# Channel attention: output squares summed by other engines, last outputs in other tiles, small operations and one load in another order

**Profiler page.** How to read it: one execution, slowest core, us unless ns; L and a number is a source line. 1 busy time by engine, 2 the same in 40 slices (tenths; PEclk the granted TensorE clock), 3 DMA queues, 4 the chain that set the end, 5 groups by cost and what they waited for, 6 DMA issues and landing times.

```text
span 666.7 us, 10990 instructions
## 1 busy us (share of the span) xinstructions
PE 617.3 (93%) x4084; PEld 328.5 (49%) x4084; DVE 478.6 (72%) x527; ACT 433.1 (65%) x940; POOL 97.8 (15%) x97
## 2 busy tenths in 40 slices
PE   2897899999999989999999999999999999998962
PEld 1632556555555345455556345455556355675210
DVE  2674488687957669649996669549886569398586
ACT  1446385958584956859594866859494876766661
POOL 3000020302030502122020312022020310000040
PEclk9679899999999999999999999999999999999995
DMA  9427886769648686379858565378538455674175
GB/s 200 68 47 156 172 191 159 148 148 190 151 94 174 133 205 163 85 194 209 212 120 203 103 163 165 87 195 214 141 85 212 94 131 159 168 209 110 28 187 145
DMA packets 86428, 100.33 MB, mean 150 GB/s; under 512 B 13604, under 2 KB 63336, under 8 KB 86376
## 3 DMA queue, kind: packets, MB, share of 16 engines
q1 hardware_dynamic: 85680, 99.19, 63.6%
q10 hardware_dynamic: 696, 0.45, 0.3%
HBM read 35.11 MB, written 12.58 MB: 72 GB/s over the span
## 4 chain that ended last, share of the span: by engine, by line
PE 76%; DVE 10%; ACT 5%; issue 3%; DMA 2%; SPq 2%; POOL 0%; ACTq 0%; DVEq 0%; POOLq 0%
PE slot L1129 23%; PE slot L1144 20%; PE stat L1111 7%; PE slot L1158 6%; PE slot L1187 6%; PE gs L1170 5%; PE slot L1123 3%; PE slot L1191 3%; DMA qkT<-in_L_conv_wv_dram 2%; DVE z L831 1%; SPq L361 1%; DVE vt L831 1%; DVE xs L831 1%; ACT Yq L597 1%; PE slot L1064 1%
## 5 line engine op out<-in xcount | busy, mean ns | idle before, releaser
L1144 PE MATMUL slot<-P,wdw 128*64 128x256 f32 x1536 | 178.8, 387 | 3.0 <-issue 3.0
L1129 PE MATMUL slot<-z,wT 64*128 64x512 f32 x768 | 178.9, 604 | 1.1 <-DVE z L823 0.7
L831 DVE SCALAR_TENSOR_TENSOR vt<-Yv,dw_v,vt 128x1024 f32<-128x1024 f32 x120 | 168.6, 1405 | 1.8
L1144 PEld LDWEIGHTS slot<-P,wdw 128*64 128x64 f32 x1536 | 108.6, 138 | 72.8 <-issue 24.2
L666 ACT ACTIVATE acc<-slot 128x1024 f32<-128x1024 f32 x48 | 49.3, 1026 | 102.2 <-PE slot L1144 102.2
L1129 PEld LDWEIGHTS slot<-z,wT 64*128 64x128 f32 x768 | 70.6, 187 | 84.8 <-issue 82.0
L831 DVE SCALAR_TENSOR_TENSOR vs<-Yv,dw_v,vs 128x1024 f32<-128x1024 f32 x56 | 71.6, 1278 | 10.6 <-ACT Yv L626 10.6
L472 POOL TENSOR_TENSOR gsum<-z 128x512 f32<-128x512 f32 x13 | 27.5, 2112 | 308.2 <-ACT z L531 308.2
L637 ACT ACTIVATE acc<-acc 128x256 f32<-128x256 f32 x168 | 68.0, 426 | 0.0
L597 ACT ACTIVATE Yq<-slot,bias 128x512 f32<-128x512 f32 x96 | 60.8, 693 | 0.0
L1158 PEld LDWEIGHTS slot<-ident,acc 128*128 128x128 f32 x384 | 41.9, 141 | 23.2 <-issue 22.1
(11 more groups left out here) (176 smaller groups left out, 661.7 us busy)
## 6 DMA issues: line engine op xcount, KB each, us to landing
P<-Yq SPq DMA_DIRECT2D x384, 132.0 KB, 3.2
z<-in_x_dram SPq DMA_DIRECT2D x30, 384.0 KB, 5.7
xr<-in_x_dram SPq DMA_DIRECT2D x26, 384.0 KB, 7.1
xs<-in_x_dram SPq DMA_DIRECT2D x24, 384.0 KB, 5.7
out_dram<-xr SPq DMA_DIRECT2D x24, 384.0 KB, 5.9
qkT<-in_x_dram SPq DMA_DIRECT2D x4, 384.0 KB, 6.5
out_dram<-qkT SPq DMA_DIRECT2D x4, 384.0 KB, 4.2
xr<-in_x_dram SPq DMA_DIRECT2D x6, 128.0 KB, 11.1
```

Source lines behind the costliest of these rows:

```text
L831: nc.vector.scalar_tensor_tensor(out=o, in0=src, scalar=wcol, in1=o, op0=ALU.mult, op1=ALU.add).then_inc(done if n == ROUNDS else step, 1)
L1129: last = nc.tensor.matmul(dst[:, HN * j:HN * j + HN], wT[half(j), g, 128 * t:128 * t + 128], zb[half(j), g, :], start=(g == 0), stop=(g == ...
L1144: last = nc.tensor.matmul(dst[64 * i:64 * i + 64, PX * p:PX * p + PX], wdw[:, NG * t + g, dd, :], P3[:, t, g, :].rearrange("p (a e) -> p a ...
```

**Timings so far.**

- median of 3 runs: 668.9 us (667.9 to 669.7)
- profiled execution, its own time: 668.42 us
- span of the profile: 666.7 us
- TensorE (PE) busy: 617.3 us (93%)
- VectorE (DVE) busy: 478.6 us (72%)
- ScalarE (ACT) busy: 433.1 us (65%)
- GpSimd (POOL) busy: 97.8 us (15%)
- chain that ended last, by engine: PE 76%, DVE 10%, ACT 5%
- TensorE's clock granted, mean: 0.97 of full

**Reference program.**

```python
B, C, H, W = (4, 192, 64, 64); n_heads = 8; d = C // n_heads; L = H * W
def _L0_conv_ref(x, wq, wk, wv, dwq, dwk, dwv, scale, ln1_w, ln1_b, ln2_w, ln2_b):
    x_norm = _layernorm_c(x, ln1_w, ln1_b)
    q = _dwconv3x3(_conv1x1(x_norm, wq), dwq)     # k and v in the same way
    ...
    q = q / jnp.maximum(jnp.linalg.norm(q, axis=-1, keepdims=True), EPS_NORM)   # k too
    attn = jax.nn.softmax(jnp.einsum('bndl,bnel->bnde', q, k) * scale[None], axis=-1)
    out = jnp.einsum('bnde,bnel->bndl', attn, v).reshape(B, C, H, W)
    return _layernorm_c(out, ln2_w, ln2_b)
...
x = x + _L0_conv_ref(_gn(x), ...)                 # _gn: group norm over 32 groups
```

**Modification.** Six edits. (1) In the order strings `o0@10` stands in step 15 ahead of `d2`, the two outputs behind it move up, and `ovar@10` stands in step 16. (2) The last pair of chunks (14, 15) fills the slots in another arrangement: the middle slot holds the last group of both chunks; each chunk has its own sum of squares, all on VectorE. (3) The sums of squares of chunks 12 to 15 leave GpSimd for VectorE, and the variances of chunks 10 and 11 are made from two parts: two matmuls into one tile, the second on the squares of the third group. (4) VectorE waits for copies by a semaphore of their own, and ScalarE squares ahead of copying for the third group from chunk 10 on. (5) The first stages of group norm (1 to 3) stand ahead of the statistics and the first taps, and stages 4 and 5 at rounds 2 and 4. (6) The DMA queue loads the statistics chunk 6 behind the first replications of chunk 0. The small tile `dk` has memory of its own.

```diff
@@ -69,9 +69,9 @@
     CH - 2: "d0 d1 T0 d2 T1 T2",
-    CH - 1: "d0 gram@14 d1 T0 d2 T1 T2 gram",
-    CH: "n o0@10 rk o1@10 at o2@10",
-    CH + 1: "o0@12 ovar@10 o1@12 ovar@11 o2@12 o0@14 ovar@12 o1@14 ovar@13 o2@14 ovar@14 ovar@15",
+    CH - 1: "d0 gram@14 d1 T0 o0@10 d2 T1 T2 gram",
+    CH: "n o1@10 rk o2@10 at ovar@10",
+    CH + 1: "o0@12 ovar@11 o1@12 o2@12 o0@14 ovar@12 o1@14 ovar@13 o2@14 ovar@14 ovar@15",
 }
@@ -186,7 +186,7 @@
         rstd2 = sb("rstd2", [128, HN])
-        dk = osq[0:32, 1, 0:384].rearrange("p (u c) -> p u c", u=12)
+        dk = sb("dk", [32, 12, 32])
@@ -220,7 +220,7 @@
         xr_late = [sem(f"xr_late{i}") for i in range(4)];
-        o_mm = sem("o_mm"); o_done = sem("o_done"); ow_last = sem("ow_last"); x3_in = [sem(f"x3_in{g}") for g in range(3)]; osum_half = sem("osum_half"); osum_done = sem("osum_done"); ovar_done = sem("ovar_done")
+        o_mm = sem("o_mm"); o_done = sem("o_done"); o_copied = sem("o_copied"); sq_half = sem("sq_half"); x3_in = [sem(f"x3_in{g}") for g in range(3)]; osum_half = sem("osum_half"); osum_done = sem("osum_done"); ovar_done = sem("ovar_done")
         ln2_step = sem("ln2_step"); r2_done = sem("r2_done"); fin_done = sem("fin_done")
@@ -238,6 +238,13 @@
             return late_sq[:, (q - LATE_OUT) // 2, g] if q >= LATE_OUT else osq[:, min(g, 1)]
+        def last_banks(g):
+            return (((0, 0), (0, 1)), ((0, 2), (1, 2)), ((1, 0), (1, 1)))[g]
+        def last_square(i, g):
+            return late_sq[:, 1, 0:G3].rearrange("p a (i n) -> p i a n", i=2)[:, i, g]
@@ -288,6 +295,10 @@
             what, n, c = RING[at]
+            if what == "o" and c == CH - 6 and n == 2:
+                return o_copied, 1
+            if what == "o" and c == LATE_OUT and n == 2:
+                return o_copied, 2
             return {"o": (o_done, out_n(c, n)), "d": (devac_done, c * NQ + n + 1),
@@ -380,13 +391,15 @@
                         replicate(e, t, EARLY if e % 4 < 3 else EARLY + LATE)
+                    if t == NQ - 1 and d == -1:
+                        load_stats(6)
                     if t == 0 and d >= 0 and stats_of(d + 1):
                         replicate(e, t, LATE)
-                if d < 0:
+                if d in (-3, -1):
                     load_stats(stats_of(d + 1))
@@ -484,10 +497,6 @@
                     sum_out(d - 4)
-            sum_out(LATE_OUT)
-            pool.wait_ge(o_done, out_n(CH - 2, 1))
-            late = square_of(CH - 2, 0)
-            nc.gpsimd.tensor_tensor(late, late, square_of(CH - 2, 1), ALU.add).then_inc(osum_half, 1)
@@ -643,10 +652,15 @@
                     act.wait_ge(fin_done, q)
-                if q == CH - 2 and g == 2:
+                if q == CH - 2:
+                    last_evacuate(g, ps)
+                    return
+                if g == 2 and q >= CH - 6:
+                    if q < LATE_OUT:
+                        act.wait_ge(osum_half, q // 2 + 1)
                     nc.scalar.activation(square_of(q, g), ps[:, :], ACT.Square).then_inc(o_done, 1)
                     nc.scalar.activation(out_pair(q)[:, :, g], ps[:, :].rearrange("p (i n) -> p i n", i=2), ACT.Copy,
-                                         scale=vec[:, g, 2:3]).then_inc(ow_last, 1)
+                                         scale=vec[:, g, 2:3]).then_inc(o_copied, 1)
                     return
@@ -655,6 +669,17 @@
                 nc.scalar.activation(square_of(q, g), ps[:, :], ACT.Square).then_inc(o_done, 1)
+            def last_evacuate(g, ps):
+                banks = last_banks(g)
+                for n, (i, gg) in enumerate(banks):
+                    last = nc.scalar.activation(last_square(i, gg), ps[:, HN * n:HN * n + HN], ACT.Square)
+                last.then_inc(o_done, 1)
+                for n, (i, gg) in enumerate(banks):
+                    last = nc.scalar.activation(out_pair(CH - 2)[:, i, gg], ps[:, HN * n:HN * n + HN], ACT.Copy,
+                                                scale=vec[:, gg, 2:3])
+                last.then_inc(o_copied, 1)
@@ -864,10 +889,17 @@
+            def copied(q):
+                if q < CH - 6:
+                    dve.wait_ge(o_done, out_n(q - q % 2, 2))
+                else:
+                    dve.wait_ge(o_copied, {10: 1, 11: 1, 12: 2, 13: 2, 14: 4, 15: 5}[q])
             def scale_output(q):
                 dve.wait_ge(r2_done, q + 1)
-                dve.wait_ge(o_done, out_n(q - q % 2, 2))
+                copied(q)
                 nc.vector.tensor_tensor(ob, ob, spread(factor), ALU.mult).then_inc(fin_half, 1)
@@ -906,6 +939,14 @@
+            def add_last_squares(i):
+                dve.wait_ge(o_done, out_n(CH - 2, 1 + i))
+                first = last_square(i, 0)
+                nc.vector.tensor_tensor(first, first, last_square(i, 1), ALU.add).then_inc(sq_half, 1)
+                dve.wait_ge(sq_half, i + 1)
+                nc.vector.tensor_tensor(first, first, last_square(i, 2), ALU.add).then_inc(osum_done, 1)
             def softmax(b, stage):
@@ -915,11 +956,9 @@
                     dve.wait_ge(rn_done, b + 1)
-                    if b > 0:
-                        dve.wait_ge(osum_done, min(2 * b, 5))
                     col = rn[:, :].rearrange("p (u o) -> p u o", o=1).to_broadcast([32, 12, 32])
                     eye = ident[0:32, 0:32].rearrange("p (o c) -> p o c", o=1).to_broadcast([32, 12, 32])
-                    nc.vector.tensor_tensor(dk, col, eye, ALU.mult).then_inc(dk_done, 1)
+                    nc.vector.tensor_tensor(dk[:, :, :], col, eye, ALU.mult).then_inc(dk_done, 1)
                 elif stage == 3:
@@ -1005,23 +1044,21 @@
                         sum_squares(d + 2)
+                    if gn:
+                        for stage in range(1, 4):
+                            group_norm((d + 3) // 4, stage)
                     if stats_of(d):
                     group_norm((d + 4) // 4, 0)
-                if gn:
-                    group_norm((d + 3) // 4, 1)
                 if not soft:
                 for n in range(1, ROUNDS + 1):
-                    if gn:
-                        if n in (1, 2):
-                            group_norm((d + 3) // 4, n + 1)
-                        if n in (4, 5):
-                            group_norm((d + 3) // 4, n)
+                    if gn and n in (2, 4):
+                        group_norm((d + 3) // 4, 3 + n // 2)
                     if d == CH - 1 and n == ROUNDS:
@@ -1032,16 +1069,21 @@
                     center(d + 3)
-            for stage in range(1, 8):
+            for stage in range(1, 6):
                 softmax(B - 1, stage)
-            for g in (1, 2):
-                add_squares(CH - 6, g)
-            for q in range(CH - 6, CH - 3):
-                finish(q)
+            add_squares(CH - 6, 1)
+            for stage in range(6, 8):
+                softmax(B - 1, stage)
+            finish(CH - 6)
+            add_squares(LATE_OUT, 1)
+            scale_output(CH - 5)
+            add_squares(LATE_OUT, 2)
+            add_residual(CH - 5)
+            finish(CH - 4)
             scale_output(CH - 3)
-            add_squares(CH - 2, 2)
+            add_last_squares(0)
             add_residual(CH - 3)
-            dve.wait_ge(ow_last, 1)
+            add_last_squares(1)
             finish(CH - 2)
@@ -1109,6 +1151,17 @@
                 nc.tensor.matmul(stat[:, :], mean_bd[:, :], src, start=True, stop=True).then_inc(done, 1)
+            def sum_in_two_parts(tok):
+                c = tok[2]
+                free = stat_free(tok)
+                pe.wait_ge(free[0], free[1])
+                pe.wait_ge(osum_half, c // 2 + 1)
+                pe.wait_ge(o_done, out_n(CH - 6, 2))
+                cols = slice(HN * (c % 2), HN * (c % 2) + HN)
+                nc.tensor.matmul(stat[:, :], mean_bd[:, :], square_of(CH - 6, 0)[:, cols], start=True, stop=False)
+                nc.tensor.matmul(stat[:, :], mean_bd[:, :], square_of(CH - 6, 2)[:, cols], start=False, stop=True).then_inc(ovar_done, 1)
@@ -1181,6 +1234,9 @@
                 dst, v_split = slot_of(tok), vs_of(q // 2)
+                if q == CH - 2:
+                    last_output(g, dst, v_split, b)
+                    return
                 for i in range(2):
@@ -1193,6 +1249,21 @@
+            def last_output(g, dst, v_split, b):
+                for n, (i, gg) in enumerate(last_banks(g)):
+                    cols = slice(64 * gg, 64 * gg + 64)
+                    for j in range(2):
+                        nc.tensor.matmul(dst[half(j), HN * n:HN * n + HN], attn_t[:, b, cols],
+                                         vt_of(CH - 2 + i)[:, HN * j:HN * j + HN],
+                                         start=True, stop=False, tile_position=(0, 64 * j), skip_group_check=True)
+                for n, (i, gg) in enumerate(last_banks(g)):
+                    cols = slice(64 * gg, 64 * gg + 64)
+                    for j in range(2):
```

(11 more changed lines are left out.)

**Forecast.** TensorE was taken to set the time up to the last chunk, then a chain through softmax, copies, variances and VectorE's final operations. Gains of 6.4, 4.6 and 1.1 us, 12.1 off 668.9, less a microsecond's allowance, gave 657.8 us (654.8 to 662.5).

**After the run.** The edit saved 1.5% of the run time.

The kernel after takes 658.93 us (median of 4, 656.84 to 659.73) against 668.61 us before; the ratio is 0.9849 with a 95% interval of 0.9822 to 0.9876, so 9.7 us less. The profiled execution is the longest of the four, 659.73 us with a span of 658.0 us, 8.7 us under the span before.

What follows compares the result with a forecast made beforehand.

Steps and rivals of the forecast that it cites:

- the largest term: Group norm steps: small operations ahead of statistics and taps remove TensorE's waits and the slower matmuls behind, 6.4 us in all.
- two of its three terms: Gains of 4.6 us at the first replications of chunk 0 and 1.1 us net in the tail; the third was group norm.
- a microsecond for stalls that would open elsewhere: Anywhere in the kernel: a microsecond and more of the summed gain allowed for shorter stalls opening elsewhere.
- The start: First depthwise matmuls of chunk 0: moving the statistics load removes a 2.98 us wait and the lower clock, 4.6 us.
- the net: Tail: moved output tile loses 2.1 us, the last part starts 3.2 us earlier, so 1.1 us gained.
- VectorE's added work: Behind the last norm matmul: VectorE gets 1.2 us more of additions, but its operations no longer stretch beside GpSimd's.
- The strongest way to slower: Tail 5 us longer from moved tile and VectorE's sums, removed waits returning for replications or stores: 671 us; slower, chance 0.02.

**Why the prediction was right, and where a step was off.**

The prediction said 657.8 us (654.8 to 662.5), faster; measured were 658.93 us against 668.61. The direction, the range and the largest term held; the sum said 12.1 us and 9.7 came, because two of its three terms were too large. That 658.93 lies so near to 657.8 is in part luck: the prediction took off a microsecond for stalls that would open elsewhere. No new wait of TensorE opened between 66 and 600 us, and that microsecond covered part of what the two terms had too much.

**The main cause: VectorE's small operations of group norm, moved ahead of its large ones.** In steps 1, 5 and 9, TensorE's order holds two tiny matmuls of group norm that share one PSUM tile with the variances, and TensorE takes its matmuls in that order. Before, the variance matmul stood 3.17 us in step 5 and 1.40 us in step 9, until VectorE had come through two taps, and in step 5 through statistics too, to a reduction of 0.15 us; in step 5 what followed ran slower (1.54 us for 1.12, 4.87 for 3.67). The prediction put this term at 6.4 us. The edit alone took the kernel from 668.5 to 661.75 us: 6.7 us by the medians, 5.9 by the ratio of 0.9912 (0.9892 to 0.9931, so 4.6 to 7.2 us). The mechanism was only half told, though: I named the first reduction. With that reduction alone moved (and the subtraction behind it) the kernel took 669.06 us, no gain: the second small matmul then waited 3.10 us in step 5 for stages 2 and 3, two operations of 0.16 us that still stood behind the taps and the normalisation. It is the whole chain of small operations in front that pays, up to the one that the second matmul waits for.

**The start: right mechanism, term too large.** The first replications of chunk 0 waited in the DMA queue behind a load; with the load behind them TensorE's wait of 2.98 us at the first depthwise tile is gone. The prediction added 1.7 us for the lower clock behind that wait, 4.6 us in all. That is a mis-sized term: with the load moved alone the kernel took 664.68 us, 3.2 us less by the ratio (2.1 to 4.3 by its interval) and 3.8 by the medians. A slow stretch that costs about 1.65 us comes between 64 and 79 us in all eight traces: on the depthwise tiles (8.81 us for 7.13) when it falls behind the wait, on the last convolutions (3.95 to 4.54 us for 2.85) when it falls ahead. The granted clock shows it in the kernel before as 0.93 and 0.73 of full between 70 and 80 us, in the kernel after as 0.66 between 65 and 70, so a part of the time at 1.2 GHz instead of 2.4. In both it comes after stretches in which TensorE had waited, 1.97 us among them. Removing the wait did not remove the slow stretch, which only came earlier; I had read one trace and put the slow tile down to the gap in front of it. What sets its place is open: with the load unmoved it came ahead of the wait in two traces and behind it in two.

**The last steps: the net was put at 1.1 us and is nil.** The cost of the output tile moved into the last chunk was put at 2.1 us and is 2.1 to 2.2. Behind it the last operations were to start 3.2 us earlier, because the waits of 2.03 us for GpSimd and most of 3.55 us for VectorE would go; this part got 2.6 us shorter (55.6 to 53.0), although a tile of 2.9 us had left it. With the edits of the last steps alone the kernel took 668.48 us (ratio 1.0005, 0.9995 to 1.0016), and with group norm and the load alone, the last steps as before, 658.89 us, the same as the whole change.

Of what I had counted as gains, GpSimd's additions are gone, and VectorE's scaling operation and its three residual operations, which had taken 3.23 and 3.97 us beside GpSimd, take 1.75 and 2.07. The Trainium skill, "SBUF — State Buffer", section "SBUF: two separate sides", says that a VectorE operation with two SBUF inputs and a GpSimd operation that reads SBUF lock each other out of a shared port pair, whichever starts second; the trace agrees: GpSimd's addition, which had started first, ended at 635.21 us, and VectorE's operation 1.61 us behind that, where it takes 1.75 us by itself.

The waits, though, did not go. The last variances waited 5.58 us before (2.03 for GpSimd, 3.55 for VectorE) and wait 4.12 us now (1.93 and 2.19, both for VectorE). The step that was mis-sized is VectorE's added work: it was put at 1.2 us, and its additions of squares behind the last norm matmul went from 3.65 to 6.40 us, 2.75 more, in a stretch where VectorE alone makes up the last 23 us of the chain that ended last.

I had not priced two things on TensorE either. Each variance of chunks 10 and 11 takes a second matmul of 1.02 us. In the new arrangement of the last pair's tiles, the matmuls of the split channels take 1.93 us in two of the three tiles, where they took 1.09 (the first of the two lies on the chain that ended last, the second does not); by the code all of them then read the same 64 partitions, where half of them had read the other 64. The Trainium skill, "TensorE: Matmul & The Clock Gate", section "The mechanism" of its part on packing, has tiles in different row groups run at the same time; the middle tile, which still mixes both halves, agrees with 1.09 us. No run takes these costs one by one, so how they share in the lost 1.1 us is not shown.

Whether the moved tile pays is not settled. With it put back the kernel took 660.08 us against 658.93, with 2.1 us won in the last chunk and 3.3 lost behind it, but the difference of these two times is within their intervals and the two halves are read from single traces. It was no pure loss: 656.8 us, which that would have given, lies outside the interval of the run with the tile put back.

The strongest way to slower, a tail longer by 5 us and waits that come back elsewhere, did not come: no wait of TensorE over 2.2 us is left behind the first 60 us.

**What to carry to other kernels.**

An engine that works in order is stopped by the smallest operation in its stream, so look in its waits for releasers that are short and stand behind long work on another engine, and move the whole chain of them, not the first: moving one of three stages moved the wait of 3.2 us to the next small matmul and gave nothing by the median. Price a removed wait by its length; count the slow clock behind it only if traces without that wait lack the slow stretch too. In a tail, price what a rearrangement adds as carefully as what it takes away: the additions that VectorE takes over (2.75 us here, put at 1.2), the second matmul of a sum in parts (1.02 us), and a tile that no longer pairs both halves of TensorE's array (0.84 us). The large rearrangement of this tail took 2.03 us of waiting for GpSimd away and brought nothing that could be measured.

**What the runs showed of the hardware that I had not expected.**

- A short stretch with a granted clock of 0.50 (1.2 GHz) comes between 64 and 79 us in all eight traces, whatever the order of the work: it costs about 1.65 us on whichever matmuls it meets, and less when TensorE has to wait behind it anyway (the wait at the first depthwise tile was 2.98 us with the stretch behind it and 1.43 us with the stretch ahead).
- Such a stretch can fall into the last steps too. With group norm alone moved, the output matmuls at 632.97 us took 1.97 and 1.51 us instead of 1.08 and 1.03, and the part behind the last norm matmul took 56.6 us instead of 55.4 to 55.6 with the same code. A difference of 1 us between single traces of such a tail says little.
- A wait of 3.1 us in the middle of the kernel cost more than itself: with the wait at the second small matmul the turn and the depthwise tile behind it took 1.95 and 5.48 us instead of 1.07 and 3.67, 2.7 us more, at a granted clock of 0.50 between 253 and 259 us. The wait of 1.40 us in step 9 was followed by a variance matmul of 1.10 us, at full speed.
